# A fused transformer on one core: two stages of the software pipeline run in front of the loop in one section, and two behind it, with twin buffers; products on 128 rows are issued ahead of those on 64

## The edit

The five sections become three. `pre` holds a of group 0 (called d), a of group 1 and b of group 0; the loop is as before with another order; `post` holds b of group 3, c of group 2 (called e) and c of group 3. The twins d and e have their own semaphores and buffers: those of d lie in memory that chain c uses later, those of e in memory that chain a and the loaded weights have left. Within products that are split in a 128-row and a 64-row part, all 128-row parts now come first. Only small counts of semaphores are merged besides. The order of the loads on SyncE stays.

```diff
 STEPS_TEXT = {
-    "first": """
-    warm.0 warm.1=7 a_em a_en a_bc=2 warm.2 a_x0 heat.0=5 a_f1.0=4 a_f2.0 a_h2.0 heat.1=2 a_qk=5 a_e.0 a_tb=2
-    a_s.0=0 a_v=6 a_s.1=3 a_pt.0 a_e.1 a_o.0=2 a_pt.1=6 a_ot.0=5 a_o.1=6 a_ot.1 a_pr=3 a_wc.0 a_wc.1 a_wc.2 a_f1.1=5
-    a_f2.1=0 a_h2.1=6 a_ht a_u=0 warm.3=3 a_wc.3 a_in.0=2 a_in.1 a_cv.0 a_cv.1 a_cv.2 a_gt.0 a_gt.1 a_gt.2 a_pb=3
-    a_out.0=5 a_out.1=7 a_out.2=5
-    """,
-    "second": """
-    a_em b_u.1=5 b_qk=4 b_v=0 a_en a_x0 b_e.0 b_s.0 a_f1.0 b_s.1 a_f2.0 a_h2.0=1 b_n.0 a_qk=3 b_pt.0 b_e.1 a_v=6
...
+    "pre": """
+    d_en d_em d_x0=7 warm.51=3 a_bc=5 a_en d_f1.0=2 a_em=5 d_f2.0=1 d_h2.0 a_tb=5 a_x0=0 d_qk=3 a_f1.0=5 d_e.0 d_s.0
+    d_v=4 a_f2.0 d_s.1=5 d_pt.0=1 a_h2.0=4 d_o.0=3 d_e.1 d_pt.1=1 a_qk d_ot.0 a_wc.0 d_o.1=3 d_ot.1=3 a_e.0 d_pr
+    a_s.0=1 d_f1.1=4 a_e.1 a_wc.1 a_s.1=0 d_f2.1 d_h2.1 a_pt.0 d_ht=0 a_v a_o.0 a_pt.1 d_u=0 a_wc.2 a_ot.0=7 a_o.1=3
+    d_in.0 a_pb a_ot.1 d_cv.0 d_cv.1 a_pr d_in.1=2 d_cv.2 d_gt.0 a_f1.1 d_gt.1 d_gt.2 d_out.0=4 d_out.1 d_out.2=1
+    a_f2.1=3 a_h2.1=5 b_u.1 a_ht=2 b_qk a_u b_v=2 b_e.0 b_s.0 warm=3 b_s.1 b_e.1 b_n.0 b_n.1 a_in.0 b_pt.0=4 b_s.2
+    b_o.0=5 b_e.2 b_pt.1=3 b_e.3 a_cv.0 b_n.2 b_s.3=1 a_cv.1 b_o.1 b_pt.2 b_n.3 a_in.1 b_o.2 b_pt.3=4 a_cv.2
+    b_pr.0=0 a_gt.0 b_pr.1=3 a_gt.1 b_o.3=1 a_gt.2 b_pr.2=2 a_out.0 b_u.2 a_out.1=1 b_f1.0=5 b_f1.1=0 a_wc.3
+    a_out.2=3 b_f2.0 b_f2.1 b_f2.2=2 warm.52=7
     """,
...
+    "post": """
+    b_u.1=2 b_qk=4 warm b_s.0=2 b_s.1 b_n.0 b_e.0 b_e.1 e_u=1 b_v b_pt.0 b_n.1 b_s.2=1 b_o.0=7 b_pt.1 b_s.3=4 b_e.2
...
+    e_o.2=0 e_pt.3 e_pr.1 e_o.3 e_pr.2=3 c_u c_g=7 c_qk.0 c_qk.1=3 c_qk.2 c_v.0=3 c_qt.0=5 c_qt.1=2 c_s.0=5 c_e.0
...
             def a_em(w, _):
-                if w.section != "first":
-                    sp.wait_ge(S[filled("a_em")], upto(filled("a_em"), w.a - 1))
-                    if w.section == "loop":
-                        sp.wait_ge(S[filled("c_qt")], upto(filled("c_qt"), w.c - 1, 2))
-                    sp.dma_start(x_in[:, :, :], xT[w.a]).then_inc(S["x_in"], 16)
+                if w.chain == "d":
+                    return
+                if w.section == "pre":
+                    sp.wait_ge(S["early_" + filled("a_em")], upto("early_" + filled("a_em"), 0))
+                else:
+                    sp.wait_ge(w.S[filled("a_em")], w.upto(filled("a_em"), w.a - 1))
+                    sp.wait_ge(w.S[filled("c_qt")], w.upto(filled("c_qt"), w.c - 1, 2))
+                sp.dma_start(x_in[:, :, :], xT[w.group]).then_inc(w.S["x_in"], 16)
...
             def a_f1(w, j):
...
-                for first in range(2):
-                    split_product([t[:, n, first * TA:(first + 1) * TA] for n in range(3)],
-                                  lambda n, kc, r: w_tff1[r, kc, (2 * n + first) * 128:(2 * n + first + 1) * 128],
-                                  lambda n, kc, r: src[r, kc, :], fill_sem(w, ("a_f1", j)) if first else None)
+                places = ((0, 0), (1, 0), (0, 1), (1, 1), (2, 0), (2, 1))
+                split_product([t[:, bank, half * TA:(half + 1) * TA] for bank, half in places],
...
             def a_v(w, _):
...
-                for s in range(GS):
-                    tokens = slice(s * NI, (s + 1) * NI)
-                    for kc in range(2):
+                for kc in range(2):
+                    for s in range(GS):
+                        tokens = slice(s * NI, (s + 1) * NI)
                         for odd in range(2):
                             rows = slice(64 * odd, 64 * odd + 64)
                             r = rows if kc else slice(0, 128)
-                            m = pe.matmul(t[rows, s * HC:(s + 1) * HC], x1T[r, kc, tokens], wv[r, kc, odd],
-                                          start=(kc == 0), stop=(kc == 1))
+                            m = pe.matmul(t[rows, s * HC:(s + 1) * HC], w.x.x1T[r, kc, tokens], wv[r, kc, odd],
+                                          start=(kc == 0 and s == 0), stop=(kc == 1 and s == GS - 1))
...
             def a_s(w, t2):
...
-                for half in range(2):
-                    s = 2 * t2 + half
-                    for c, (rows, heads_of) in enumerate(A_PARTS):
+                for c, (rows, heads_of) in enumerate(A_PARTS):
+                    for half in range(2):
+                        s = 2 * t2 + half
```

More of the change, by code:

```diff
@@ L12 @@
+from collections import namedtuple
 from contextlib import ExitStack
@@ L92 @@
[L92 to L98, removed]
@@ L143, with plain @@
 }
+ONCE = ("a_bc", "a_tb", "a_pb", "a_wc")
+TWIN = {"d": "a", "e": "c"}
+TWIN_NAME = {"d": "early_", "e": "late_"}
+def plain(name):
+    return TWIN.get(name[0], name[0]) + name[1:]
+for twin, chain in TWIN.items():
+    for name_ in [n_ for n_ in BANKS if n_.startswith(chain + "_") and n_ not in ONCE]:
+        BANKS[twin + name_[1:]] = BANKS[name_]
+        READ_BY[twin + name_[1:]] = (lambda k, of=READ_BY[name_], twin=twin: [(TWIN_NAME[twin] + n_, v) for n_, v in of(k)])
 class PsumPlaces:
@@ L151, in __init__ @@
         holder = {}
-        for section, settled in (("first", True), ("second", True), ("loop", False), ("loop", True), ("fourth", True),
-                                 ("last", True)):
+        for section, settled in (("pre", True), ("loop", False), ("loop", True), ("post", True)):
             here, used = {}, dict.fromkeys(range(PSUM_BANKS), -1)
@@ L168, in __init__ @@
                     here[b], used[b] = unit, n
-            assert section not in ("loop", "fourth") or len(here) == PSUM_BANKS
+            assert section != "loop" or len(here) == PSUM_BANKS
             holder = here
@@ L201, with base @@
 for name_ in BANKS:
-    if name_ not in ("warm", "heat"):
-        PER_GROUP[filled(name_)] = len({unit for order in ORDER.values() for unit in order if unit[0] == name_})
-AHEAD = {name for section in ("loop", "fourth", "last") for unit in ORDER[section] if unit[0] in BANKS
+    if name_ not in ("warm", "heat") and name_[0] not in TWIN:
+        of_chain = PER_A if name_[0] == "a" and name_ not in ONCE else PER_C if name_[0] == "c" else PER_B
+        of_chain[filled(name_)] = len({unit for order in ORDER.values() for unit in order if unit[0] == name_})
+PER_GROUP = {**PER_A, **PER_B, **PER_C, **{"early_" + n_: k for n_, k in PER_A.items()},
+             **{"late_" + n_: k for n_, k in PER_C.items()}}
+TO_SP = (filled("a_em"), filled("a_ht"))
+LATEST = ("x1_tm", "x_u", "x_stats", "x_root", filled("a_out"))
+SHARED = {**{n_: "early_" + early for n_, early in zip(PER_C, [n_ for n_ in PER_A if n_ not in TO_SP])},
+          **{"late_" + n_: before for n_, before in zip(PER_C, [n_ for n_ in PER_A if n_ not in LATEST])}}
+def base(name, ahead):
+    if name in SHARED:
+        before = SHARED[name]
+        return PER_GROUP[before] * (1 if before.startswith("early_") else NG - 1)
+    return sum(PER_GROUP[second] for second, first in SHARED.items() if first == name and second in ahead)
+XSide = namedtuple("XSide", "a_emb a_bn a_mv a_root x0T x2T a_h a_kB x1T a_qT a_kT a_p a_pT a_vB a_max a_rec a_on a_oT h_tm "
+                            "xr u xpad cv sz bn mv root")
+YSide = namedtuple("YSide", "cT c_qT c_kT c_v pr pT c_oT out_rows gates")
+AHEAD = {name for section in ("loop", "post") for unit in ORDER[section] if unit[0] in BANKS
          for over, earlier in PLACES.over[section, unit] if earlier and over[0][0] == "c"
@@ L219, in sem, with cut @@
             return ctx.enter_context(nc.semaphore(name))
-        w_patch = sb("w_patch", [128, KP, D])
+        def cut(tensor, *shapes, rows=128, at=0):
+            out = []
+            for shape in shapes:
+                n = int(np.prod(shape))
+                names = "xyz"[:len(shape)]
+                sizes = dict(zip(names, shape))
+                view = tensor[0:rows, at:at + n]
+                out.append(view.rearrange("p (" + " ".join(names) + ") -> p " + " ".join(names), **sizes)
+                           if len(shape) > 1 else view)
+                at += n
+            return out
+        side_in = sb("side_in", [128, 2 * 2 * DI + KP * D])
+        w_in, w_patch = cut(side_in, (2, 2 * DI), (KP, D))
         w_ident = sb("w_ident", [128, 128])
@@ new lines, in program @@
+        l_qT, = cut(attn, (NH // 2, TB))
+        l_v, = cut(attn, (2, NH, HD2), rows=N, at=NH // 2 * TB)
+        l_kT, = cut(side_wide, (NH // 2, TB))
+        l_pr, = cut(side_tok, (2, NH * N), rows=N)
+        l_pT, = cut(side_tff2, (NH, N), rows=N)
+        l_oT, = cut(side_in, (NH * HD2 // 128, TB))
+        l_T, = cut(side_hT, (2, TB))
+        l_out, = cut(side_out, (TILES_B, D))
+        y_late = YSide(l_T, l_qT, l_kT, l_v, l_pr, l_pT, l_oT, l_out, l_gates)
+        psum_all = ctx.enter_context(nc.psum_tensor("ps", [128, PSUM_BANKS, 512], F32))
@@ L326, in program @@
+        S = {}
+        for name in PER_GROUP:
+            if name not in SHARED:
+                seconds = [second for second, first in SHARED.items() if first == name]
```

(113 more changed lines are left out.)

757 lines of the change are left out of this document (402 added, 355 removed).

## The computation

```python
def _L0_tok_ref(input, ...):                 # part of chain a
    x = jnp.einsum('bchpwq,dcpq->bhwd', xp, patch_w) + patch_b      # (16, 64, 192)
    x = _layernorm(x, ln_g, ln_b) + _sinusoidal_pe(N, D)
    identity = x
    x = sparse_attn(ff(x)) + identity        # ff: 192 -> 768 -> 192, 12 heads of 16
    return ff(x) + x

def _L0_attn_ref(x, ...):
    x = x + _ssm(_ln(x, ln1_g, ln1_b), in_proj_w, conv_w, conv_b, out_proj_w)   # mixer: chain a
    a = _attn(_ln(x, ln2_g, ln2_b), qkv_w, qkv_b, H)                            # chain b
    x = x + a @ attn_proj_w + attn_proj_b
    h = jax.nn.gelu(_ln(x, ln3_g, ln3_b) @ ffn1_w + ffn1_b, approximate=False)
    return x + h @ ffn2_w + ffn2_b

def _L0_ffn_ref(x, ...):                     # chain c
    # top 2 of 10 routed heads and 2 shared ones are gated; q and k are layer-normed per head
    ...
    attn = jax.nn.softmax(jnp.einsum('bhqd,bhkd->bhqk', q * scale, k), axis=-1)
    o = jnp.einsum('bhqk,bhkd->bhqd', attn, v)
    return (masked_gates[..., None] * o).reshape(B, N, H * HD) @ proj_w + proj_b

h = jnp.concatenate([_L0_tok_ref(x, ...), txt], axis=1)      # (16, 96, 192)
h = h + _L0_attn_ref(_layernorm(h), ...)
h = h + _L0_ffn_ref(_layernorm(h), ...)
```

## Where the time went without the edit

| what | value |
|---|---|
| median of 3 runs | 715.99 us (715.19 to 716.35) |
| the profiled execution's own time | 717.95 us |
| its span | 716.2 us |
| PE (matmul) busy | 624.8 us, 87%, 4163 instructions |
| DVE (VectorE) busy | 432.9 us, 60% |
| ACT (ScalarE) busy | 295.5 us, 41% |
| the chain that ended last | PE 75%, DVE 12%, ACT 7%, issue 4% |
| mean granted TensorE clock | 0.926 of full speed |

### Its profile

The page is one execution under the profiler, slowest core; times in us unless marked ns, Lnnn a source line. Parts: engine busy times, 40 slices in busy tenths (PEclk is TensorE's granted clock), DMA queues, the critical chain, the costliest instruction groups (busy, mean ns, idle before and its releaser), DMA issues.

```text
span 716.2 us, 10672 instructions
## 1 busy us (share of the span) xinstructions
PE 624.8 (87%) x4163; PEld 415.7 (58%) x4163; DVE 432.9 (60%) x875; ACT 295.5 (41%) x394; POOL 59.2 (8%) x56
## 2 busy tenths in 40 slices
PE   3779876989899989999998898999997989999796
PEld 2535545635656765557667565566674564766465
DVE  2112656426546586658684775667783877783984
ACT  0112221532335354357372453546453444552563
POOL 0011000011020103200000112100101010000000
PEclk9875688976999999999999999999999878999999
DMA  4596000100000000001000000000000000000000
GB/s 123 154 218 191 1 6 6 40 0 1 1 7 1 0 1 2 1 0 46 6 2 20 1 1 1 1 1 1 1 1 18 1 1 0 1 2 18 0 1 18
DMA packets 13442, 16.01 MB, mean 22 GB/s; under 512 B 6683, under 2 KB 10958, under 8 KB 13006
## 3 DMA queue, kind: packets, MB, share of 16 engines
q1 hardware_dynamic: 11790, 14.12, 7.6%
q10 hardware_dynamic: 1600, 1.18, 0.5%
HBM read 14.11 MB, written 1.18 MB: 21 GB/s over the span
## 4 chain that ended last, share of the span: by engine, by line
PE 75%; DVE 12%; ACT 7%; issue 4%; SPq 1%; POOL 1%; DMA 0%; ACTq 0%; DVEq 0%; POOLq 0%
PE ps L519 18%; PE ps L522 12%; PE ps L794 8%; PE ps L678 5%; PE ps L849 4%; DVE smax L1439 3%; PE ps L618 3%; DVE pr L1441 3%; PE ps L580 2%; PE ps L839 2%; PE ps L946 2%; PE ps L965 2%; PE ps L923 2%; PE ps L664 2%; PE ps L633 2%
## 5 line engine op out<-in xcount | busy, mean ns | idle before, releaser
L1439 DVE TENSOR_REDUCE smax<-ps 96x12 f32<-96x1152 f32 x32 | 43.2, 1351 | 32.8 <-PE ps L839 24.4
L519 PE MATMUL ps<-w_cqkv,cT 128*128 128x512 f32 (+1 forms) x136 | 59.7, 569 | 0.9 <-ACT squares L1154 0.5
L1124 ACT ACTIVATE pT<-ps 96x1152 f32<-96x1152 f32 x32 | 36.0, 1125 | 43.5 <-PE ps L849 43.3
L1118 ACT ACTIVATE pr<-pr 96x1152 f32<-96x1152 f32 x32 | 37.1, 1159 | 25.6 <-DVE pr L1441 25.5
L1449 DVE TENSOR_REDUCE psum<-pr 96x12 f32<-96x1152 f32 x32 | 42.9, 1341 | 2.1 <-ACT pr L1118 2.0
L1441 DVE TENSOR_TENSOR pr<-ps,smax 96x1152 f32<-96x1152 f32 x32 | 43.3, 1354 | 1.1
L849 PE MATMUL ps<-w_ident,pr 96*96 96x96 f32 x384 | 38.6, 251 | 5.7 <-DVE pr L1461 3.0
L849 PEld LDWEIGHTS ps<-w_ident,pr 96*96 96x96 f32 x384 | 33.5, 129 | 14.9 <-issue 10.9
L678 PE MATMUL ps<-a_wide,attn 128*64 128x512 f32 (+1 forms) x64 | 34.9, 661 | 4.0 <-POOL a_wide L1660 3.1
L522 PE MATMUL ps<-w_cqkv,cT 64*128 64x512 f32 (+1 forms) x136 | 38.0, 575 | 0.0
L519 PEld LDWEIGHTS ps<-w_cqkv,cT 128*128 128x128 f32 (+1 forms) x136 | 22.8, 182 | 24.3 <-issue 21.4
(11 more groups left out here) (244 smaller groups left out, 1292.4 us busy)
## 6 DMA issues: line engine op xcount, KB each, us to landing
x_in<-in_xT SPq DMA_DIRECT2D x3, 768.0 KB, 4.7
b_kB<-in_cqkv SPq DMA_DIRECT2D x1, 1152.0 KB
out<-out_rows ACTq DMA_DIRECT2D x4, 288.0 KB, 2.4
w_cqkv<-in_cqkv SPq DMA_DIRECT2D x2, 567.0 KB
w_cqkv<-in_cqkv SPq DMA_DIRECT2D x1, 864.0 KB
x_in<-in_xT SPq DMA_DIRECT2D x3, 256.0 KB, 4.1
w_patch<-in_patchT SPq DMA_DIRECT2D x3, 192.0 KB, 3.5
w_tff<-in_tok_ff SPq DMA_DIRECT2D x1, 576.0 KB, 6.6
```

The lines of the kernel that those rows point to most:

```text
L519: pe.matmul(out_ap, lhs(n, 0, slice(0, 128)), rhs(n, 0, slice(0, 128)), start=True, stop=False)
L1118: act.activation(pr[:, s % 2, :], pr[:, s % 2, :], ACT.Exp, scale=head ** -0.5)\
L1124: act.activation(pT[:, :, :].rearrange("p (b h) t -> p b (h t)", b=3), t[0:N, :, 0:4 * N], ACT.Copy)\
L1439: dve.tensor_reduce(mx, t, AX.X, ALU.max).then_inc(S[stage + "_max"], 1)
```

## Expected

TensorE was taken to bound the kernel, busy 142.3 of 152.3 us in a loop pass. From 716 us, 23 (front), 10 (loop) and 3 (behind the loop) were subtracted to give 680 us, range 658 to 702.

## On the chip

The edit saved 5.7% of the run time.

The changed kernel takes 675.22 us (median of 4 runs, 673.86 to 679.45) against 716.17 us of before on the same chip: a ratio of 0.9431, 95% interval 0.9379 to 0.9483. That is 41 us less. The profiled execution, with its span of 677.7 us, was the slowest of the four. All ratios leave out executions that ran clearly slower at a lower clock, such as one of 900.7 us at a mean clock of 0.63 among five of a later kernel.

A forecast was written before the change was run, and what follows sets the result against it.

The forecast's parts named there:

- The stall for the second image: In the merged front, TensorE stands still until about 65 us, with only some 11 us of d done.
- The end of the front: Work ahead of the loop ends at about 213 us: 124 us of work takes 133, plus 10 and 5, 148 in all.
- a forecast gain of 23 us in front: Ahead of the loop, the front ends 23 us earlier; the reordering takes about 8 us off its TensorE work.
- The 10 us for a low clock after the stall: In the front, about 10 us added for a low clock after TensorE's wait for the second image.
- The order of the products: In split products, alternation costs a third to half of the value product's 4.14 us, less of the score product's 4.20.
- The 10 for the order: In the loop, the reordering gains about 5 us in each of two passes, 10 in all.
- Behind the loop 3 us: After the loop, order nearly the old one, c of the last group still alone: a gain of 3 us.
- The slow side: Front after the stall: clock stays near 0.65, 124 us of work last over 190, kernel about 723 us; chance 0.05.

## Afterwards

### Why the prediction was right, and where its terms were not

The forecast was 680 us, with a range of 658 to 702, and 675.2 was measured. The largest cause of the 41 us is the new order inside the split products: with that order alone the kernel before took 691.2 us against 715.7, 24.5 us less. The rest of the change, with the old order inside the products, took 698.0 us, 17.7 us less; the two add up to 42. Of those 17.7 us the front ahead of the loop gave 5.8 in the trace and the two passes of the loop 9.9, so most of them come from the loop's new list of units and not from the merge of the sections.

- **The stall for the second image was forecast and came.** The forecast was that TensorE would stand still until about 65 us, since the image is issued behind all weights and is now wanted early. It waited 38.04 us, up to 67.4. With the image loaded early the kernel took 646.1 us, so the stall costs 29 us.
- **The end of the front, forecast at 213 us, came at 217.8.** From the restart it needed 150.4 us where 148 were forecast, with TensorE busy 136.5 us at a granted clock of 0.93, 127 us at full clock against 124. But the parts inside were mis-sized. Of a forecast gain of 23 us in front I gave the order about 8 and left 15 to the merge. With the order alone the front ended 13.4 us earlier than before (222.8 us); all the rest added only 5 (217.8). The merge pays for its filled gaps with the stall: with the image loaded early the front ended at 187.5 us. The 10 us for a low clock after the stall came out in size and not in place. The clock was 0.63 only until 73.7 us, then 1.00 until 170 us, and 0.57 from 170 to 190; the mean of 0.93 over the 150.4 us is a loss of about 10 us, of which some 2 lie right behind the stall.
- **The order of the products was read as a saving on changes between 128 and 64 rows only.** That fits the value product, whose neighbours wrote different halves already in the old order: seven changes became one, 2.58 us became 1.69 in the loop. It does not explain the score product, 3.22 to 1.66 us, for which the prediction allowed less than half. That one multiplies 1536 columns. A plain product on 128 rows and 128 columns of weights takes from 620.92 to 623.69 us, 2.77, for as many. So 1.66 can't be a serial run: the two products, which write different halves of the partitions, run side by side, and the trace has two of their instructions starting together at 262.2 us, 643 and 644 ns long. In the old order a change of rows stood between them each time, and its first instruction was alone from 285.7 us until the next began at 286.2; the 3.22 us against 2.77 also show that the narrow weights alone were no faster. The kernel before had the same gain in a product without any change of rows, which writes the two halves in turn: 1.52 us for 1536 columns on 64 columns of weights, against 2.78 on 128. An estimate with 0.15 us for a change (0.89 us by six, from the value product) and 2.77 us for a serial run fits all four: 2.77 + 3 x 0.15 = 3.2 (3.22 measured), half of 2.77 + 0.15 = 1.5 (1.66 and 1.69), half of 2.77 + 7 x 0.15 = 2.4 (2.58). The price read off a row in front (4.20 us) was besides taken where the clock was reduced (0.68 from 160 to 180 us). No run here has the price of a change by itself.
- **The loop gained 16.6 us where 10 were forecast.** The 10 for the order were right: with the order alone the two passes were 9.7 us shorter. Missed was the new list of units in the loop, which I had not priced. With the old list put back into the changed kernel the passes took 296.2 us instead of 289.1, and the kernel 682.9 us. That list is also shorter by four dummy products, whose results nobody reads, 3.5 us of TensorE's time. In the whole kernel 13 such products are gone, 14.1 of the 46 us by which TensorE's busy time fell; the forecast has no term for them. Behind the loop 3 us were forecast and 3.5 measured.
- **The slow side did not come.** It supposed a granted clock near 0.65 for the whole front after the stall; it was 0.52 in the stall and 0.93 after it.

So the stall and the direction were foreseen, but that the total was this near is luck: the merge in front was given 10 us too much, the order there about 5 too little and the list of the loop nothing where it brought 7, and these errors nearly cancel. What stays open is the clock. The new list alone, in the kernel before, gave shorter passes in the trace (296.3 instead of 305.7 us) and yet no shorter run (711.3 against 711.4 us, ratio 0.9989, 0.9944 to 1.0033), at a mean clock of 0.913 to 0.930 against 0.926 to 0.951. In the changed kernel too the passes ran at 0.96, against 1.00 and 0.99 with the old list. Whether the missing dummy products or the missing waits lower the clock, no run tells.

### What to carry to other kernels

Two chains merged into one section want their second input earlier than the two sections did; move that load with the merge: in this kernel, where TensorE takes its units in a fixed order, one late load held it for 38 us, and that cost 29 of a possible 70 us. Where a product has parts of unlike rows, try all of one shape together, and products that write different halves of the partitions next to each other: here that order alone brought 24.5 us, and the score product went from 3.22 to 1.66 us. And price every list that the diff replaces, also the one that seems only shuffled, and count what has dropped out of it. Compare two kernels at the same mean clock as well, before a gain in the trace is called lost.

### What the runs showed of the hardware

- Two float32 products on 128 rows and 64 columns of weights, next to each other and on different halves of the output partitions, ran side by side (two instructions under way at once, both started at 262.2 us, 643 and 644 ns): 1.66 us instead of 3.22 at full clock, 3.02 instead of 5.95 at a granted clock of 0.50. Six parts of 256 columns that write the halves in turn took 1.52 us, six on 128 columns of weights 2.78, all at full clock.
- Six fewer changes between 128 and 64 rows took 0.89 us off the value product, an estimate of about 0.15 us each from 2.58 and 1.69 us at full clock.
- 16.4 us less busy time on TensorE shortened the kernel by 2.6 to 9.0 us only; the executions at the lower granted clocks (0.918 to 0.925) were the longer ones (707.4 to 711.1 us), the one at 0.934 took 701.8. The kernel before with the new list of the loop alone was at 0.913 to 0.930, the kernel before as it was, timed beside it, at 0.926 to 0.951.
- In the stall of 38 us the granted clock was 0.52 (30 to 67.4 us), and 0.50 from 40 us to its end. In the 150 us of dense work behind it, it was 0.93: 0.63 for the first 6.3 us, 1.00 for the next 96, 0.57 from 170 to 190 us; in the thin first section of the kernel before (65 to 119.6 us, TensorE busy 39.9 of 54.6 us) it was 0.70.
